# An attention and expert kernel: the first group's layer norm ahead of its keys, and a second DMA queue for the second group's queries

## The edit

- x_in for group 0 is loaded first of all; its statistics run ahead of the projection weights' splits on DVE. AHEAD puts x's norm, transpose and query projection between the steps of the keys.
- Group 0 and 1 hold x's transpose and q in a bank of p_y where p_t served before (x_bank; from group 1 on it is p_t again), so they don't wait for k to be read from p_t.
- The splits of the three projections are waited for one by one; the router's split, wT's clearing and the pick copy move behind, to V_OUT on DVE. GpSimd's clearing of v_rows and its building of the pick matrix move behind x's norm.
- Group 1's second half of queries (8 of its 16 transfers) is issued by GpSimd, after group 0's scores; the first half stays on SyncE behind the 16 of group 1's keys.
- In group 0 the attention output alternates between p_m and a bank of p_y (o_bank).

```diff
@@ -62,8 +62,8 @@
     NORM1, XN1, V_OUT, TURN_X, Q_OUT, V_MOVE = 10, 12, 13, 15, 17, 19
-    AHEAD = [(0, 0), (0, TURN_C), (0, K_OUT), (0, K_MOVE), (0, NORM1), (0, XN1), (0, TURN_X), (1, NORM1), (0, Q_OUT), (0, Q_OUT + 1),
-             (1, XN1), (0, V_OUT), (0, V_MOVE), (1, TURN_C), (1, K_OUT), (1, TURN_X), (1, Q_OUT)]
+    AHEAD = [(0, 0), (0, NORM1), (0, TURN_C), (0, XN1), (0, K_OUT), (0, TURN_X), (0, K_MOVE), (0, Q_OUT), (0, Q_OUT + 1),
+             (1, NORM1), (1, XN1), (0, V_OUT), (0, V_MOVE), (1, TURN_C), (1, K_OUT), (1, TURN_X), (1, Q_OUT)]
@@ -319,6 +319,14 @@
+        def x_bank(g):
...
+            return p_t[:] if begun(g) else p_y[:, 0, :]
...
+        def o_bank(g, r):
...
+            return p_y[:, 1, :] if r % 2 and not begun(g) else p_m[:]
@@ -329,7 +337,7 @@
-            return (S * n - 1) * SPREAD
+            return (S * n - min(n, 2)) * SPREAD
@@ -344,6 +352,7 @@
         def _(sp):
+            sp.dma_start(x_in[:, 0], x_v[0]).then_inc(x_loaded, 16)
@@ -363,11 +372,10 @@
                     load_c(0)
-                    load_x(0, 0)
+                    sp.wait_ge(x_loaded, 16)
...
                                  up_w.rearrange("e d h -> d e h")).then_inc(up_loaded, 16)
-                    sp.wait_ge(x_loaded, 16)
@@ -391,7 +399,7 @@
                     spread(sp, 0, q_rows_of, q_placed)
-                    if begun(g):
+                    if begun(g, 2):
@@ -434,13 +442,11 @@
         def _(pool):
-            sel = raw_pick().rearrange("p (e m) -> p e m", e=E)
...
             nc.gpsimd.memset(earlier[:], 1.0).then_inc(pool_const, 1)
-            nc.gpsimd.memset(sel, 0.0).then_inc(pool_const, 1)
...
             nc.gpsimd.memset(e_base[:], E_BASE).then_inc(pool_const, 1)
-            pool.wait_ge(pool_const, 4)
+            pool.wait_ge(pool_const, 3)
...
@@ -471,10 +463,30 @@
                     inv_root(g, 0)
-                if slot == Q_OUT + 1 and not begun(g):
...
-                    pool.wait_ge(q_hi_ready, 1)
-                    pool.wait_ge(q_lo_ready, 1)
+                if slot == XN1 and not begun(g):
...
+                    pool.wait_ge(xn_ready[0], 1)
+                    nc.gpsimd.memset(v_rows[:], 0.0).then_inc(v_zeroed, 1)
+                    pool.wait_ge(v_zeroed, 1)
+                    for hp in range(2):
+                        for r in range(PAIRS):
+                            nc.gpsimd.memset(v_rows[SEQ * hp:SEQ * (hp + 1), r, :, hp, DH * T:], 1.0).then_inc(v_zeroed, 1)
+                    pool.wait_ge(v_zeroed, 1 + 2 * PAIRS)
...
+                    sel = raw_pick().rearrange("p (e m) -> p e m", e=E)
+                    nc.gpsimd.memset(sel, 0.0).then_inc(pool_const, 1)
+                    pool.wait_ge(pool_const, 6)
+                    nc.gpsimd.affine_select(out=sel, in_=sel, compare_op=ALU.not_equal, fill=1.0, base=0,
+                                            pattern=[[-1, E], [0, P]], channel_multiplier=1).then_inc(pool_const, 1)
+                    pool.wait_ge(pool_const, 7)
+                    nc.gpsimd.affine_select(out=sel, in_=sel, compare_op=ALU.not_equal, fill=1.0, base=-E,
+                                            pattern=[[-1, E], [0, P]], channel_multiplier=1).then_inc(pool_const, 1)
+                if g == 0 and slot == Q_OUT + 1 or g == 1 and slot == K_MOVE:
...
+                    pool.wait_ge(q_hi_ready, g + 1)
+                    pool.wait_ge(q_lo_ready, g + 1)
+                    if g:
+                        pool.wait_ge(scores_ready, PAIRS)
@@ -528,7 +540,7 @@
                     act.wait_ge(x_turned, g + 1)
-                    nc.scalar.copy(xT_hi[:], p_t[:]).then_inc(xT_hi_ready, 1)
+                    nc.scalar.copy(xT_hi[:], x_bank(g)).then_inc(xT_hi_ready, 1)
@@ -568,6 +580,8 @@
                     act.wait_ge(av_done, PAIRS * g + r - 1)
+                    if r == 2 and not begun(g):
+                        act.wait_ge(pT_ready, r)
@@ -614,21 +628,25 @@
-            dve.wait_ge(w_turned, 1)
-            for i in range(3):
-                w = p_m[:, i * D:(i + 1) * D]
-                w = w.rearrange("p (t h d) -> p h d t", h=2, d=DH) if i == 1 else w.rearrange("p (j s d) -> p s d j", s=S, d=DH)
-                to = lambda t, i=i: t[:, i, :].rearrange("p (a b c) -> p a b c", a=2, b=DH)
-                nc.vector.tensor_copy(to(w_hi), w).then_inc(w_step, 1)
-                dve.wait_ge(w_step, i + 1)
-                nc.vector.tensor_tensor(to(w_lo), w, f32(to(w_hi)), ALU.subtract).then_inc(w_split_done, 1)
-            nc.vector.tensor_copy(r_both[:, 0], r_raw[:]).then_inc(w_step, 1)
-            dve.wait_ge(w_step, 4)
-            nc.vector.tensor_tensor(r_both[:, 1], r_raw[:], f32(r_both[:, 0]), ALU.subtract).then_inc(w_split_done, 1)
...
-            nc.vector.memset(f32(wT[:]), 0.0).then_inc(zeroed, 1)
-            dve.wait_ge(pool_const, 8)
-            nc.vector.tensor_copy(pick[:].rearrange("p e m -> p (e m)"), raw_pick()).then_inc(pick_ready, 1)
+            def split_projections():
...
+                dve.wait_ge(w_turned, 1)
+                for n, i in enumerate((0, 2, 1)):
+                    w = p_m[:, i * D:(i + 1) * D]
+                    w = w.rearrange("p (t h d) -> p h d t", h=2, d=DH) if i == 1 else w.rearrange("p (j s d) -> p s d j", s=S, d=DH)
+                    to = lambda t, i=i: t[:, i, :].rearrange("p (a b c) -> p a b c", a=2, b=DH)
+                    nc.vector.tensor_copy(to(w_hi), w).then_inc(w_step, 1)
+                    dve.wait_ge(w_step, n + 1)
+                    nc.vector.tensor_tensor(to(w_lo), w, f32(to(w_hi)), ALU.subtract).then_inc(w_split_done, 1)
...
+            def split_router():
...
+                nc.vector.tensor_copy(r_both[:, 0], r_raw[:]).then_inc(w_step, 1)
+                dve.wait_ge(w_step, 4)
+                nc.vector.tensor_tensor(r_both[:, 1], r_raw[:], f32(r_both[:, 0]), ALU.subtract).then_inc(w_split_done, 1)
+                nc.vector.memset(f32(wT[:]), 0.0).then_inc(zeroed, 1)
+                dve.wait_ge(pool_const, 8)
+                nc.vector.tensor_copy(pick[:].rearrange("p e m -> p (e m)"), raw_pick()).then_inc(pick_ready, 1)
@@ -671,6 +689,10 @@
                     moments(g, 0, x_in[:, odd])
+                    if not begun(g):
+                        split_projections()
+                if slot == V_OUT and not begun(g):
+                    split_router()
@@ -684,7 +706,7 @@
                     dve.wait_ge(xT_hi_ready, g + 1)
-                    nc.vector.tensor_tensor(xT_lo[:], p_t[:], f32(xT_hi[:]), ALU.subtract).then_inc(xT_lo_ready, 1)
+                    nc.vector.tensor_tensor(xT_lo[:], x_bank(g), f32(xT_hi[:]), ALU.subtract).then_inc(xT_lo_ready, 1)
@@ -696,10 +718,10 @@
                         dve.wait_ge(q_placed, q_moves(g))
-                    if g == 1:
-                        dve.wait_ge(q_placed_by_pool, SPREAD)
+                    if begun(g) and not begun(g, 3):
+                        dve.wait_ge(q_placed_by_pool, SPREAD * g)
                     dve.wait_ge(q_made, g + 1)
-                    by_half = p_t[:].rearrange("p (r b k) -> p b r k", b=2, k=SEQ)
+                    by_half = x_bank(g).rearrange("p (r b k) -> p b r k", b=2, k=SEQ)
@@ -721,8 +743,10 @@
                 dve.wait_ge(av_done, PAIRS * g + r + 1)
-                o = p_m[:, 0:T * 4 * (DH + 1)].rearrange("p (t b h d) -> p b t h d", t=T, b=2, h=2)
+                o = o_bank(g, r)[:, 0:T * 4 * (DH + 1)].rearrange("p (t b h d) -> p b t h d", t=T, b=2, h=2)
                 inv = inv_sum[:].rearrange("p (t h) -> p t h", h=2)
+                if r and not begun(g):
+                    dve.wait_ge(o_read, r)
@@ -882,12 +906,10 @@
             pe.wait_ge(w_loaded, 64)
-            pe.wait_ge(pool_const, 5)
+            pe.wait_ge(pool_const, 4)
...
-            pe.wait_ge(w_split_done, 4)
@@ -916,12 +938,16 @@
+                    if not begun(g):
+                        pe.wait_ge(w_split_done, 1)
...
-                    if begun(g, 2):
+                    if not begun(g):
+                        pe.wait_ge(w_split_done, 4)
+                    if begun(g, 2) or not begun(g):
@@ -937,16 +963,18 @@
                         pe.wait_ge(v_ready, g + 1)
-                    else:
+                    elif begun(g):
...
                         pe.wait_ge(k_lo_ready, g + 1)
-                    turn(p_t, xn).then_inc(x_turned, 1)
+                    turn(x_bank(g), xn).then_inc(x_turned, 1)
...
+                    if not begun(g):
+                        pe.wait_ge(w_split_done, 2)
...
                     pe.wait_ge(xT_lo_ready, g + 1)
-                    three(p_t[:], w_hi[:, 2, :], w_lo[:, 2, :], xT_hi[:], xT_lo[:]).then_inc(q_made, 1)
+                    three(x_bank(g), w_hi[:, 2, :], w_lo[:, 2, :], xT_hi[:], xT_lo[:]).then_inc(q_made, 1)
@@ -957,8 +985,8 @@
                         pe.wait_ge(q_placed, q_moves(g + 1))
-                        if not begun(g):
-                            pe.wait_ge(q_placed_by_pool, SPREAD)
```

(10 more changed lines are left out.)

## What the kernel has to compute

```python
def xattn(q, k, v, Wq, Wk, Wv):          # q = layernorm(x), k = v = ctx
    qp, kp, vp = relu(q @ Wq.T), relu(k @ Wk.T), relu(v @ Wv.T)
    E = NORM * jnp.einsum('bqhd,bkhd->bhqk', qh, kh)      # 16 heads, NORM = 8 ** -0.5
    return jnp.einsum('bhqk,bkhd->bqhd', softmax(E), vh)
def ffn(x, router_w, up_w, down_w):
    topk_weights, topk_indices = top_k(softmax(x @ router_w), 4)   # then divided by their sum
    h = gelu(jnp.einsum('bsd,edh->bseh', x, up_w))                 # E = 8, H = 512
    expert_outputs = jnp.einsum('bseh,ehd->bsed', h, down_w)
    return sum(topk_weights[..., None] * gathered, axis=2)
x = x + xattn(layernorm(x), ctx, ctx, Wq, Wk, Wv)
x = x + ffn(layernorm(x), router_w, up_w, down_w)
```

## Baseline

| | before |
|---|---|
| median of 3 runs (lowest to highest) | 1187.12 us (1186.71 to 1187.58) |
| the profiled execution's own time | 1186.77 us |
| its span in the profile | 1185.0 us |
| mean granted TensorE clock | 0.986 of full speed |
| PE busy (share of the span) | 1103.7 us (93%) |
| DVE busy | 959.6 us (81%) |
| ACT busy | 688.6 us (58%) |
| POOL busy | 702.3 us (59%) |

### Profiler output for the unedited kernel

How to read it: one execution, slowest core, us unless ns; L and a number is a source line. 1 busy time by engine, 2 the same in 40 slices (tenths; PEclk the granted TensorE clock), 3 DMA queues, 4 the chain that set the end, 5 groups by cost and what they waited for, 6 DMA issues and landing times.

```text
span 1185.0 us, 18686 instructions
## 1 busy us (share of the span) xinstructions
PE 1103.7 (93%) x5987; PEld 918.4 (78%) x5987; DVE 959.6 (81%) x1937; ACT 688.6 (58%) x1110; POOL 702.3 (59%) x559
## 2 busy tenths in 40 slices
PE   3466999999999999999999999999999999999997
PEld 2365878888887878888787888878788888878875
DVE  6465898887889888888888888888888888887876
ACT  2133666565666656556665755656575665666564
POOL 4125476664747566474756557485655748566683
PEclk9977999999999999999999999999999999999999
DMA  6954362624335262433527243352724345350000
GB/s 144 120 58 41 42 57 45 49 36 48 39 53 55 46 57 32 46 40 52 53 45 62 34 42 42 51 50 45 63 36 42 41 50 49 46 45 10 1 10 9
DMA packets 132927, 55.95 MB, mean 47 GB/s; under 512 B 86240, under 2 KB 131680, under 8 KB 132832
## 3 DMA queue, kind: packets, MB, share of 16 engines
q1 hardware_dynamic: 131872, 53.70, 39.1%
q0 software_dynamic: 384, 0.53, 0.6%
q10 hardware_dynamic: 576, 0.52, 0.3%
HBM read 12.78 MB, written 4.19 MB: 14 GB/s over the span
## 4 chain that ended last, share of the span: by engine, by line
PE 53%; DVE 14%; SPq 12%; DMA 9%; issue 6%; POOL 3%; ACT 1%; ACTq 0%; DVEq 0%; POOLq 0%
SPq L328 12%; DMA q_rows<-q_lo 9%; PE p_m L1003 8%; PE p_u L893 6%; PE p_y L893 5%; PE p_u L895 5%; PE p_u L894 5%; PE p_y L895 5%; PE p_y L894 5%; PE p_s L969 4%; PE p_s L985 4%; DVE probs L753 2%; DVE xn L666 2%; DVE h_hi L867 2%; PE p_y L1050 1%
## 5 line engine op out<-in xcount | busy, mean ns | idle before, releaser
L513 POOL TENSOR_TENSOR h_lo<-h_full,h_hi 128x512 fp32r<-128x512 f32 x256 | 345.0, 1353 | 272.2 <-DVE h_hi L867 249.4
L599 ACT ACTIVATE h_full<-p_u 128x512 f32<-128x512 f32 x512 | 307.3, 600 | 337.6 <-PE p_u L895 328.3
L870 DVE TENSOR_TENSOR h_lo<-h_full,h_hi 128x512 fp32r<-128x512 f32 x256 | 242.7, 954 | 41.3 <-ACT h_hi L604 37.8
L893 PE MATMUL p_u<-x_hi,up_hi 128*128 128x512 f32 x512 | 217.2, 424 | 0.0
L893 PE MATMUL p_y<-h_hi,dn_hi 128*128 128x512 f32 x512 | 205.3, 401 | 2.8 <-DVE h_lo L870 1.0
L895 PE MATMUL p_u<-x_hi,up_lo 128*128 128x512 f32 x512 | 202.2, 395 | 0.0
L894 PE MATMUL p_u<-x_lo,up_hi 128*128 128x512 f32 x512 | 201.7, 394 | 0.0
L895 PE MATMUL p_y<-h_hi,dn_lo 128*128 128x512 f32 x512 | 201.7, 394 | 0.0
L894 PE MATMUL p_y<-h_lo,dn_hi 128*128 128x512 f32 x512 | 201.1, 393 | 0.0
L867 DVE CAST h_hi<-h_full 128x512 fp32r<-128x512 f32 x272 | 132.7, 492 | 22.5 <-ACT h_full L599 20.3
L604 ACT ACTIVATE h_hi<-p_u 128x512 fp32r<-128x512 f32 x240 | 143.0, 596 | 0.0
(11 more groups left out here) (131 smaller groups left out, 1636.7 us busy)
## 6 DMA issues: line engine op xcount, KB each, us to landing
k_rows<-k_hi SPq DMA_DIRECT2D x124, 64.0 KB
k_rows<-k_lo SPq DMA_DIRECT2D x124, 64.0 KB
q_rows<-q_hi SPq DMA_DIRECT2D x124, 64.0 KB
q_rows<-q_lo SPq DMA_DIRECT2D x124, 64.0 KB
c_in<-in_ctx_dram SPq DMA_DIRECT2D x16, 256.0 KB, 9.2
x_in<-in_x_dram SPq DMA_DIRECT2D x16, 256.0 KB, 9.2
v_rows<-v_sb SPq DMA_DIRECT2D x64, 64.0 KB, 5.6
out_dram<-c_in SPq DMA_DIRECT2D x16, 256.0 KB, 5.3
```

Of the source, the lines that this page charges most:

```text
L513: nc.gpsimd.tensor_tensor(h_lo[:, slot % NH, :], h_full[:, slot % NH, :], f32(h_hi[:, slot % NH, :]), ALU.subtract).then_inc(h_lo_pool, 1)
L599: nc.scalar.activation(h_full[:, slot % NH, :], p_u[:, slot % 2, :], ACT.Gelu_apprx_tanh).then_inc(h_full_ready, 1)
L870: nc.vector.tensor_tensor(h_lo[:, slot % NH, :], h_full[:, slot % NH, :], f32(h_hi[:, slot % NH, :]), ALU.subtract).then_inc(h_lo_dve, 1)
L893: nc.tensor.matmul(out, lhs_hi, rhs_hi, start=start, stop=False)
```

## Timing with the edit

Faster: a run takes 1.3% less time than it did.

| | before | changed |
|---|---|---|
| median | 1187.15 us (4 runs, 1186.71 to 1187.58) | 1172.17 us (4 runs, 1169.82 to 1174.13) |
| ratio, 95% interval | | 0.9873 (0.985 to 0.9896) |
| profiled execution's own time, span | 1186.77, 1185.0 us | 1173.81, 1172.0 us |
| group 0's queries in place, first scores start | 50.38 us | 44.71 us |
| group 0's four score blocks made (SyncE's next key transfer starts) | 59.42 us | 53.74 us |

The ratio, the changed kernel's time over that of the kernel before, stands for 15.1 us (12.3 to 17.8) off 1187.15.

A forecast was written before the change was run, and what follows sets the result against it. The prediction took the spreading of q and k in the first 100 us to set the chain, the later steady state unchanged. Gains of 6 + 6 + 1 = 13 us off 1187.15 gave 1174 us, range 1166 to 1181.

The forecast's parts named there:

- the two stages: First 100 us: PE idles for q_lo 12.6 us until 50.3 for group 0, 10.7 us until 100.15 for group 1.
- 6 us for group 0: Group 0's wait for q_lo: queries land at 44 to 45 us in place of 50.3, about 6 us earlier.
- 6 us for group 1: Group 1's transfers after 59.42 us: 34.5 us in place of 40.7, some 6 us gained.
- 1 us for the clock: Early stages: fewer idle stretches at half clock give another 1 us.
- The router's cast of 2.94 us leaves the keys' path: Group 0's prologue: without this cast ahead of the keys, k should be ready some 2 us sooner.
- x's norm and projection run beside the keys: Group 0's prologue: x's norm, turn and projection run beside k, so q_hi begins near 17 us, not 24.88.
- three queues that overlap: Group 0's transfers: three queues overlap earlier, at 73 GB/s with several queues against 50 with SyncE alone.
- 24 at 1.27 us: Group 1's transfers: the 24 left on SyncE's queue at 1.27 us each take 30.5 us.
- A share for GpSimd: Group 1's transfers: perhaps 4 us more where GpSimd's eight share the engines, making 34.5 us.
- the second output bank takes about 3 us off that branch: After group 1's scores: router's weights, ready at 98.3 us, are the next floor; the bank shortens their branch about 3 us.

## Looking back

### Why the prediction was right: the second queue, and a sooner start of the keys

The change made the kernel 15.1 us faster (12.3 to 17.8), from 1187.15 to 1172.17 us; 1174 was forecast, and the direction, the size and the two stages were right. More than half of the gain is the second DMA queue for group 1's queries: with these 16 transfers put back on SyncE alone, and all else of the change kept, the kernel took 1181.12 us, 8.95 us more, or 7.8 us less gained on the kernel before beside it. The remaining gain, 7.2 us, comes mostly ahead of group 0's scores, from a prologue in which keys and queries start sooner: in the trace of that kernel these scores start at 46.44 us, 3.9 us sooner than before.

That the total came out so near is in part luck. The forecast was 6 us for group 0, 6 us for group 1 and 1 us for the clock; in the traces the turn of the router's weights comes 5.67 us earlier by group 0's stage and 9.20 us by group 1's, and the clock takes 1.9 us back, 13.0 us in all.

Point by point:

- **The router's cast of 2.94 us leaves the keys' path.** Right, with more effect than forecast: 2 us were forecast, and the keys' first transfer starts at 12.09 us in place of 15.62. The cast, 128x8, took 2.94 us while GpSimd cleared k_rows and v_rows, and ended at 9.61 us, just behind v_rows' clearing (9.58); without that neighbour it took 0.17 us at 25.11. GpSimd's clearing in the kernel before (start us, us):

```profile
5.07 3.51 POOL L458 MEMSET k_rows<- 128x4096 f32 x1
8.52 1.06 POOL L459 MEMSET v_rows<- 128x1152 f32 x1
9.64 0.55 POOL L463 MEMSET v_rows<- 64x16 f32 x8
```

  The Trainium skill, SBUF — State Buffer, section Who interferes with whom, says that VectorE copies and casts in their two-port modes share a port pair with GpSimd and that the second to come waits for the whole instruction. The trace agrees that the cast, which came second, was held; it was held through two of GpSimd's instructions.
- **x's norm and projection run beside the keys, q near 17 us for 24.88.** Right, and sooner: q_hi starts at 14.57 us.
- **Group 0's queries land at 44 to 45 us, 6 us earlier: 2 from the start, some 4 from three queues that overlap.** The sum came out (scores at 44.71 us for 50.38, 5.67 us), but both terms were mis-sized. The keys' start gave 3.5 us; the overlap gave about 2.1, for from the keys' start to the scores it took 32.6 us in place of 34.8. The rates behind the overlap, 73 GB/s with several queues and 50 with SyncE alone, compare keys with queries: with keys alone, SyncE and ScalarE together moved 67 GB/s in the kernel before (20 to 24 us), and SyncE by itself, for group 1, moved 67 as well (60 to 70 us):

```profile
60.00:70.00 10.00, 9.31 (x56) 8.90 (x55) 6.44 (x9) 7.21 (x9) 0.80 (x1) 1.00 0.50 67
```

  In the changed kernel GpSimd's queries are through at 36.3 us in place of 44.2, but while they move beside the keys, the keys slow down: their last transfer lands at 35.1 us, later than before (34.4), though they start sooner. Nor is the early norm what carries this stage. The kernel before with the router's split, wT's clearing and the pick copy alone moved behind took 1178.18 us (0.9915, 0.99 to 0.9929), and its group 0 scores start at 40.79 us, 3.9 us sooner than in the changed kernel. Its key packets took 51 ns (median) where those of before took 127 and of the changed kernel 140. With the keys held there until the loads had landed, they took 127 ns again, and the kernel 1188.45 us. So in that kernel the early start of the keys decides, by itself or with the loads that still run then; but with the up weights' load moved so that it still ran when the changed kernel's keys started, they stayed at 124 ns. What makes the packets fast is not settled.
- **Group 1's transfers take 34.5 us in place of 40.7: 24 at 1.27 us, and 4 more for GpSimd's share of the engines.** The direction was right, the size not: from the first issue to the scores they took 28.1 us (53.74 to 81.81). A share for GpSimd was rightly put in, at 4 us for some 2; the term that was mis-sized is 1.27 us for each of the eight queries left on SyncE's queue, a mean over keys and queries. The times of the landings and the packets, worked out from the traces' records, tell the two apart:

```
group 1's transfers                            before        changed
16 of keys on SyncE, first issue to landing    18.5 us       20.6 us
queries behind them on SyncE, to landing       16 in 22.3    8 in 7.2
a query's packet of 256 bytes, median          53 ns         32 ns
GpSimd's 8 of queries, landed at               none          69.9 us
```

  So GpSimd's eight did cost SyncE's keys 2.1 us. But the eight queries left on SyncE's queue took 0.90 us each, where the sixteen took 1.39 us each. The same shows in the other traces: 52 to 53 ns in all four kernels in which SyncE alone carried group 1's queries, 28 to 32 ns in all four in which GpSimd carried half. Why they are faster then is open. The Trainium skill, DMA: Bandwidth & Descriptors, section Issuing engines are not separate DMA queues, says that issuing from several engines saves only the time to start a transfer, usually little. Here the transfers took 12.6 us less, and the measurement decides. The Trainium skill, DMA: Bandwidth & Descriptors, section Why a DMA increments its semaphore by 16 and not by 1, has a reason that may bear on it: a transfer uses at most as many of the 16 engines as divide its outermost sizes, 8 for these blocks of 8 rows; for SyncE and ScalarE these are always the lowest-numbered, while GpSimd's move on from transfer to transfer. The trace agrees on the eight: SyncE's queue shows eight packets of 4 bytes for each of its transfers in the kernel before, and its keys ran at a share of 0.50 of 16 engines. The records here don't name the engine of a packet, so that this is the cause is not shown, nor whether SyncE's queue or the engines that it uses were the limit.
- **Then the router's weights end last, and the second output bank takes about 3 us off that branch.** Right. With the second queue alone added to the kernel before, the time fell by 5.6 us and not by the 12 or more by which the transfers landed sooner; in its traced execution (1187.8 us) the turn waited 4.93 us for the router's weights. With one output bank put back into the changed kernel, the turn of the router's weights came 3.12 us later (92.67 us for 89.55) and the time rose by 3.1 us to 1175.29 (2.0 us by what each gains on the kernel before beside it), though the intervals of the two times overlap.
- **Fewer stretches at half clock give another 1 us.** Wrong in its sign, in the profiled run. The time at half clock did shrink, from an estimated 27 to 24 us by the granted clock of the 10 us windows, but it now ends behind the turn. The turn of the weights comes 14.87 us earlier, the next score block only 12.9 us earlier (93.78 us for 106.68), about as much as the span (13.0). Before, the clock was back at full when the turn started (0.99 from 104 to 108 us); in the changed kernel the windows show 0.50 of full speed from 80 to 90 us and 0.78 from 90 to 100, and the turn's four matmuls took 1.02 us in place of 0.60.

Windows of the kernel before and of the changed kernel (span of the window, busy us of PE, PEld, DVE, ACT, POOL, granted clock, DMA share, GB/s), and the next score block of each:

```profile
104.00:108.00 4.00, 4.00 (x27) 3.45 (x26) 3.00 (x5) 2.75 (x6) 2.85 (x3) 0.99 0.00 0
106.68 1.00 PE L969 MATMUL p_s<-k_rows,q_rows 128*128 128x128 f32 x8
...
80.00:90.00 10.00, 5.91 (x19) 3.96 (x19) 5.04 (x15) 2.77 (x5) 7.90 (x5) 0.50 0.35 51
90.00:100.00 10.00, 10.00 (x43) 8.41 (x42) 6.90 (x10) 4.43 (x9) 6.39 (x5) 0.78 0.01 2
93.78 1.27 PE L997 MATMUL p_s<-k_rows,q_rows 128*128 128x128 f32 x8
```

In the changed kernel PE is fully busy from 90 us on, while the clock is not yet full: these 2 us are given back.

### What to carry to other kernels

Where a chain waits for many small transfers, divide the time from the first issue to the last landing by the number of transfers, for one queue and for each kind of transfer by itself: a mean over keys and queries hid here that the queries took longer than the keys. If the queue takes a steady time for each while the DMA share is well under 1, try to move part of them to another queue, and look at once for the next branch, since here it capped a gain of 12 us at 6 until it was shortened as well. A tiny instruction that takes microseconds in a prologue can be worth more than its own time when a whole chain of transfers starts behind it. When several parts of a change land together, measure the smallest alone: moving the router's split, wT's clearing and the pick copy behind brought group 0's scores to 40.79 us, the whole change to 44.71.

### What the runs showed that was not expected

Group 0's keys move in 1,024-byte packets between the same tiles in every kernel here. They took 51 ns in the kernel before with only the router's split, wT's clearing and the pick copy moved behind, and 124 ns or more (medians) in every other kernel, at the same DMA share of 0.57 where this was compared: 170 against 67 GB/s. A start on idle DMA engines was slow in all three kernels in which it was seen; a start behind running loads was fast in that one kernel and slow in the changed kernel and in its three variants. Group 1's 256-byte query packets show two speeds as well, 52 to 53 ns with SyncE's queue alone and 28 to 32 ns with half of them on GpSimd's. What sets the speed stays open.
